# Three unread TensorE products per token taken out of a token chain

## The edit

Three of the four `keep_busy` calls that a token makes are removed: one ahead of the products with the last token's gradient, one behind the product for the hidden rows, and one ahead of the wait for the padded error. The one of 384 columns ahead of the wait for the error (`dp_ready`) stays, and so do those of a group's first token and of `setup`.

```diff
@@ step(g, n) on TensorE @@
                     if n == 0:
                         keep_busy(ps_pred, 384)
                         need(pe, h0_ready, g + 1)
-                    if n:
-                        keep_busy(ps_dp, 128)
                     for half, bank in enumerate(h_banks):
...
                     if n:
                         mm(ps_hr[:, 0:F], gk[:, :], dh[:, :], start=True, stop=True).then_inc(hr_psum, 1)
-                    keep_busy(ps_dp, 128)
                     for at, (half, (r, j, b)) in enumerate((h, image) for h in range(2) for image in images()):
...
                     mm(ps_lr[0:C, P:P + B], dp[:, :], columns(ident[:, :], n), start=True, stop=True).then_inc(dpt_psum, 1)
-                    keep_busy(ps_da, 128)
                     need(pe, dp_pad_ready, q + 1)
```

## The computation

```python
def _mlp(params, z):
    W0, W1, P0, P1 = params
    h = jax.nn.silu(z @ W0 + z @ P0)
    return h @ W1 + h @ P1
def loss_fn(params, kk, vv):
    return jnp.mean((_mlp(params, kk) - vv) ** 2)
def step(carry, xs):
    cp, cm = carry
    k_t, v_t, q_t, a_t, th_t, e_t = xs
    g = jax.vmap(jax.grad(loss_fn))(cp, k_t, v_t)
    nm = jax.tree_util.tree_map(lambda m, gg: m * s(e_t) - s(th_t) * gg, cm, g)
    np_ = jax.tree_util.tree_map(lambda p, m: p * (1.0 - s(a_t)) + m, cp, nm)
    out_t = jax.vmap(_mlp, in_axes=(0, 0))(np_, q_t)
    return ((np_, nm), out_t)
```

## The kernel as it stood

| | before |
|---|---|
| time, median of 3 (range) | 11771.95 us (11771.74 to 11774.95) |
| the profiled execution, its time | 11771.69 us |
| its span | 11770.0 us |
| TensorE (PE) busy | 10738.0 us, 91% |
| VectorE (DVE) busy | 6264.1 us, 53% |
| ScalarE (ACT) busy | 3885.1 us, 33% |
| GpSimd (POOL) busy | 3213.6 us, 27% |
| unread products in the fast weights (L1091) | x2016, 608.1 us, mean 386 ns |

### Its profile

The page is one execution under the profiler, slowest core; times in us unless marked ns, Lnnn a source line. Parts: engine busy times, 40 slices in busy tenths (PEclk is TensorE's granted clock), DMA queues, the critical chain, the costliest instruction groups (busy, mean ns, idle before and its releaser), DMA issues. The chain is left out here.

```text
span 11770.0 us, 254544 instructions
## 1 busy us (share of the span) xinstructions
PE 10738.0 (91%) x87568; PEld 6624.3 (56%) x87568; DVE 6264.1 (53%) x17573; ACT 3885.1 (33%) x7109; POOL 3213.6 (27%) x5969
## 2 busy tenths in 40 slices
PE   7999999968888888859989989989969999999999
PEld 5666666645555555536656656656644444444444
DVE  7888888856666666633333333333324444444444
ACT  4555555535555555511111111111102222222222
POOL 4655555535555555510100100100100000000000
PEclk9999999979999999969999999999989999999999
DMA  0000000000000000000000000000000000000000
GB/s 7 12 12 12 12 12 12 12 14 14 15 15 15 15 15 15 15 11 2 2 3 2 2 3 2 2 3 2 2 3 11 9 9 9 9 9 8 8 9 9
DMA packets 324801, 103.56 MB, mean 9 GB/s; under 512 B 301143, under 2 KB 324379, under 8 KB 324379
## 3 DMA queue, kind: packets, MB, share of 16 engines
q1 hardware_dynamic: 323708, 96.32, 3.5%
q10 hardware_dynamic: 672, 0.80, 0.0%
HBM read 57.60 MB, written 65.14 MB: 10 GB/s over the span
## 5 line engine op out<-in xcount | busy, mean ns | idle before, releaser
L642 POOL TENSOR_SCALAR k_rows<-kt,head_mask 64x196 f32<-64x196 f32 x3840 | 1691.8, 457 | 1289.3 <-ACT kt L520 1237.0
L1700 PE MATMUL e_bank<-e_xt,e_w 128*128 128x512 f32 x3136 | 1604.5, 641 | 0.0
L567 DVE TENSOR_REDUCE row_max<-bank 128x8 f32<-128x392 f32 x1024 | 576.1, 563 | 972.3 <-PE bank L446 960.7
L530 ACT COPY probs_t<-bank 128x512 f32<-128x512 f32 x1024 | 600.3, 586 | 1409.0 <-PE bank L457 1384.6
L446 PE MATMUL bank<-k_rows,q_rows 128*64 128x392 f32 x3840 | 1004.1, 547 | 4.7 <-POOL k_rows L642 4.5
L1700 PEld LDWEIGHTS e_bank<-e_xt,e_w 128*128 128x128 f32 x3136 | 558.9, 196 | 788.4 <-issue 786.2
L1748 DVE TENSOR_SCALAR e_hid<-e_bank 128x512 f32<-128x512 f32 x784 | 538.2, 689 | 780.2 <-PE e_bank L1700 761.9
L470 PE MATMUL bank<-v_blk,probs_t 128*64 128x18 f32 x16384 | 925.5, 214 | 1.7 <-DVE oa L593 1.7
L470 PEld LDWEIGHTS bank<-v_blk,probs_t 128*64 128x64 f32 x16384 | 823.5, 138 | 169.2 <-issue 160.2
L1746 ACT ACTIVATE e_hid<-e_bank 128x512 f32<-128x512 f32 x784 | 468.2, 597 | 1275.0 <-PE e_bank L1700 1275.0
L1719 PE MATMUL e_bank<-e_hid,e_w 128*64 128x512 f32 x3136 | 869.1, 633 | 0.0
(11 more groups left out here) (363 smaller groups left out, 18467.3 us busy)
## 6 DMA issues: line engine op xcount, KB each, us to landing
first<-xo SPq DMA_DIRECT2D x256, 49.0 KB
xa<-shifted_in SPq DMA_DIRECT2D x256, 49.0 KB
second<-xo SPq DMA_DIRECT2D x256, 49.0 KB
e_xg<-x_tokens SPq DMA_DIRECT2D x98, 128.0 KB, 2.2
out<-e_res SPq DMA_DIRECT2D x98, 128.0 KB, 2.0
x_tokens<-second SPq DMA_DIRECT2D x112, 85.8 KB
shifted_in<-first SPq DMA_DIRECT2D x112, 36.8 KB
shifted_in<-first SPq DMA_DIRECT2D x16, 224.0 KB
```

Source lines behind the costliest of these rows:

```text
L530: nc.scalar.copy(probs_t[:, p % 2, :, :].rearrange("p a b -> p (a b)"), ps_pt[p % 2][:, :]).then_inc(pt_ready, 1)
L567: nc.vector.tensor_reduce(row_max[:, p % 2, :], s, AX.X, ALU.max).then_inc(max_ready, 1)
L642: i = nc.gpsimd.tensor_scalar(rows_of(group)[0:C, u, windows, h, :], src_k, head_mask[:, h:h + 1], 1.0, ALU.mult, ALU.mult)
L1700: nc.tensor.matmul(ps_h[n % 4][:, :], w1[:, e, half * P:(half + 1) * P], xt[:, u, :], start=True, stop=True).then_inc(h_psum, 1)
```

## Timing with the edit

| | before | after |
|---|---|---|
| time, median of 6 (range) | 11771.56 us (11769.27 to 11774.95) | 11722.22 us (11719.09 to 11724.26) |
| the profiled execution, its time | 11771.69 us | 11719.09 us |
| its span | 11770.0 us | 11717.2 us |

What follows compares the result with a forecast made beforehand. Each token was taken as one chain of dependent steps, where an unread product costs only if still streaming when the next operand arrives. Gains of 61 + 13 + 0 = 74 us took 11,772 to 11,698 us, range 11,668 to 11,742.

Steps and rivals of the forecast that it cites:

- the largest term: Unread product behind the hidden rows' product: delays the prediction's sixteen-image loop by 0.31 us in 196 tokens, 61 us back.
- the one ahead of the padded error: Unread product before the padded error's wait: 0.14 of 0.20 us is hand-over, 0.06 us back in 224 tokens, 13 us.
- the one ahead of the last token's gradient: Unread product before the gradient's products: ends about when VectorE's gradient arrives, so nothing counted.
- a fall of the clock: TensorE in the opened gaps: a 2.50 us stretch at 0.50 per token adds 280 us, about 11,978; slower by over 0.2%: 0.09.
- a stretch of the chain with 7.83 of 10.00 us busy: In the chain before the change: kept clock 1.00 despite longer waits than the change opens, so slowing got little weight.

## Looking back

### Why the prediction was right in direction and its gain half as large again

**The main cause.** Two of the three unread products stood on the chain of dependent steps that each token is, and their streaming came back: 0.22 us in each of 196 tokens for the one behind the product for the hidden rows, and 0.06 us in each of 224 for the one ahead of the wait for the padded error, 43 + 13 = 56 us. About 6 us were given back in short stops of TensorE. That leaves 50 us; the whole chain of tokens, from its first instruction to the last answer, lost 48.5 us, and the kernel went from 11771.56 to 11722.22 us, 49.3 us less. With the product behind the hidden rows' product taken out alone, the kernel took 11725.87 us against 11769.75, 43.9 us less. With these two out and the remaining one of the three put back, the chain lost 56.6 us.

**The step that failed** is the size of the largest term. The prediction took the time from the start of the unread product behind the hidden rows' product to the start of the loop behind it, 0.31 us, and made it 61 us; it came to 43 us. Only 0.22 us of it was the product, two passes some 0.11 us apart. The other 0.10 us lies between the last pass of a product with weights 128 columns wide and the first of the loop's, with weights 32 columns wide, and it is there with and without the unread product: it now stands behind the hidden rows' product. A start-to-start time holds the next hand-over too; what removal gives back is the difference of two such times. From the hidden rows' product to the loop it was 0.83 us before and is 0.60 us after.

**Right: the other two products.** For the one ahead of the padded error the prediction counted 0.06 us a token, by an estimate of 0.14 us for the hand-over from ScalarE; after the change that hand-over shows as 0.14 us. With this product out alone the steady token fell from 9.69 to 9.64 us and the chain by 14.1 us; the time was 11761.08 against 11769.75 us, with an interval that just reaches no change. For the one ahead of the last token's gradient the prediction counted nothing: with it out alone the kernel took 11770.44 against 11769.75 us.

**Missed: short stops.** After the change TensorE stops for about 0.12 us between the two halves of the products that read the last token's gradient, in 56 of 196 tokens (8 before); this costs some 6 us. With the unread product ahead of these products put back, 8 tokens stop and the kernel takes 11713.94 us, a ratio of 0.9952 to the kernel before, where the change has 0.9958; the intervals overlap. It looks as if that product covered the stops, but the traces speak against it. In seven traces, of this kernel before and after and of five variants, 140 of 157 stops have a packet of the instruction queue that starts within 0.80 us of the second half, and none of the 1,215 tokens without a stop has one there. With the product put back, such packets come at that place in 7 tokens, and all 7 stop. With the product out alone, only 12 tokens stop; with the change and one no-op more in each token 55 stop, 18 of them tokens that did not stop before. So the stops go with the place at which instructions are brought in, which moved with each of these edits. That the refill itself holds TensorE is not shown by a run of its own.

**Right, but for a weak reason: the clock.** The prediction gave little weight to a fall of the clock, since a stretch of the chain with 7.83 of 10.00 us busy had kept 1.00. In two stretches of the kernel after, one token and most of one chunk, the clock did keep 1.00. But that stretch of the kernel before lies between two groups, and its two long waits stand outside the tokens:

```profile
6591.41 3.68 PE L1239 MATMUL f_bank<-f_ident,f_s 128*128 128x128 f32 x32 [0.87 <-DVE f_s L1445]
...
6596.07 0.27 PE L1102 MATMUL f_bank<-f_ident,f_now 128*64 128x128 f32 x1 [0.98 <-ACT f_xnow L1289]
```

The same reason would also have cleared the fourth product, the one of 384 columns at the wait for the error, and there it is wrong: with that one out as well, a stretch with 19.12 of 23.00 us busy, a higher share, still ran at 1.00 and the next one at 0.50, and the kernel took 12221.62 us, 3.7% more than before the change. There a wait of 0.90 us returns in each token of 9.4 us. The Trainium skill, "TensorE: Matmul & The Clock Gate", section "A second HAM failure mode: psum-queue depth-cycling", tells of a kernel in which short idle spells between groups of matmuls make the clock swing between its two levels. The trace of that run agrees: the granted clock goes from 1.00 to 0.50, to 0.94 and to 0.50 again within 44 us.

### What to carry to other kernels

Price an unread product by whether it still streams when the next operand has arrived, and by the difference of two start-to-start times, with and without it; here the one that ended inside a wait cost nothing, and taking it out gained nothing. Do not take from the busy share of one stretch that a wait may be opened: the same kernel kept full clock within the token chain with waits of 0.25 to 0.29 us in each token and lost it with one of 0.90 us more. Keep the filler of the longest wait, cut those that stick out into the chain, and time each alone. When a count of stops changes with an edit, look at what else falls at the same place before you credit the edit with it.

### What the runs showed that was not expected

- The step from a product with weights 128 columns wide to a loop of products with weights 32 columns wide takes about 0.10 us beyond the last pass's own streaming: from the start of that pass to the loop it is 0.205 us behind the unread product, whose passes start 0.109 us apart, and 0.309 us behind the hidden rows' product, whose last pass gave way to the next product after 0.216 us before the change. A semaphore wait stands at the same place; no run separates the two.
- Short stops of TensorE go with the place where instructions are brought in: the start of an instruction packet within 0.80 us of the second half of the gradient's products marks 140 of 157 stops and none of 1,215 tokens without one. 8 tokens stopped before the change and 56 after it.
- With the fourth product out, 83 of the 196 times from one copy of the padded error to the next within a group run at 1.00 and take 9.42 us; 94, at a mean granted clock of 0.62 to 0.63, take 13.67 us, and 19, at about 0.84, take 11.0 us.
